# First residual image loaded into another place and earlier, and the first spectra load issued by ScalarE

## The chip, the cores and the metric

One Trainium2 chip, eight cores, one program on each. Every core works on two of the sixteen images and needs nothing from the others. The metric is the device time of the slowest core in microseconds. A kernel's time is the median of its runs.

## The reference, cut to what matters

The input is x, [16, 32, 128, 128] in f32. Two residual blocks follow each other:

```
x = x + irfft2( mix( rfft2(groupnorm(x)) ) )      # 64 x 32 low modes, a complex 32x32 matrix over channels for each
x = x + proj( v * layernorm( ifft2( fft2(q) * fft2(k) ) ) + b )   # on 8x8 patches
     q, k, v = depthwise convolutions (3x3, 7x7, 7x7) of 1x1 convolutions of groupnorm(x)
```

What the change touches lies at the seam between the two blocks. The first block's mixed spectrum goes through an inverse transform over rows, then over columns. The result is added to x: that sum is the residual x of the second block, and its mean and square give the second group norm.

## The kernel before

**Stages.** A core does stage 1 (row and column transforms, group norm) for both its images, then mixes both at once in four chunks of modes (`pe_mix`), each chunk with 4 MB of weights `Wm` in four loads. Each chunk has two halves; a half's end counts one on the semaphore `mixed`. VectorE joins real and imaginary parts into `ys` (`dve_join`, line 1356), and each chunk's `ys` is stored to a DRAM buffer `spectra` in eight pieces: six from SyncE (SP), two from GpSimd (`store_spectra`, line 529). When all 32 pieces have landed, one image's spectrum is loaded back in another layout as `Y` (line 450, 512 KB). TensorE turns `Y` into rows (`pe_rows`, line 723, 256 matmuls in four groups); ScalarE copies each group out of PSUM (`act_rows`, line 1085); TensorE makes the columns in eight pieces (`pe_cols`, line 744) and VectorE adds each piece to x (`dve_cols`, line 1366). A column piece goes to one of two PSUM banks, so piece f+2 waits for the add of piece f. Then group norm statistics, the normalized image in two f16 parts `xh` and `xl`, a rearranged copy `xs` by DMA, the 1x1 convolutions (line 775), the depthwise ones (line 785), and the rest of the second block, for image 0 and then for image 1.

**The filter tables.** TensorE also builds the depthwise filter matrices `T` from a `basis` in 16 fills (`pe_taps`, line 996). Four of them stand ahead of 18 matmuls of no use (`pe_warm`, line 938), four behind, and then `pe_rows(0)`. ScalarE and VectorE copy the fills out in turn (lines 1253, 1556).

**Orders.** Every engine's order is written out by hand; semaphores alone tie engines to each other. SP's order around the change: stores of chunks 0 to 3, each waiting for its joins; `tables` (480 KB) and `small_w` (144.5 KB); a wait until all stores have landed (`y_out`, `y_out_pool`); the load of `Y` for image 0; a wait until it has landed (`y_in`); the load of x for image 0 into `x1n`, in four quarters of 32 partitions and 512 KB (`sp_x`, line 443); a wait for the end of the mix; `basis` 2 and 3 (784 KB each); the 2 MB of `T` for v; and the load of `Y` for image 1, behind the last rows of image 0. SP's loads and stores run in queue q1, ScalarE's in q10, GpSimd's in q0; q8 brings instructions.

**Places.** `early` holds what is dead by the second block: `Wm0`, `Wm1`, `Wm2` at 0, 32 and 64 KB of each partition, `Wm3` behind, then the arrays of stage 1 and `ys`. `T` (48 KB), `xk` (51 KB), `xs` and `x1n` are laid over the same bytes from 0 on; `x1n` begins at about 135 KB, where `ys` and its neighbours are.

Of the kernel before, what the change touches and what calls it, by code (L numbers as in the profile page):

```python
# [28 lines left out]
ALU = mybir.AluOpType  # L29
# [4 lines left out]
BATCH, C, H, W = 16, 32, 128, 128  # L34
B = BATCH // NCORES
P = 128
# [5 lines left out]
BANK = 512  # L42
# [3 lines left out]
HL = 4  # L46
HQ = H // HL
PIX = HQ * W
# [3 lines left out]
PP = PS * PS  # L52
# [17 lines left out]
NCH = G * GC  # L70
# [7 lines left out]
COL_BANK = (6, 0)  # L78
# [25 lines left out]
CHUNKS = 4  # L104
QH = M1 // 4 // 2
GRP = 4
# [15 lines left out]
EARLY_T = 2 * BASIS_FILLS  # L122
T_DVE = [f for f in range(EARLY_T) if f % 2 == 1]
T_ACT = [f for f in range(T_FILLS) if f not in T_DVE]
# [99 lines left out]
def build(nc, x, x_by_row, mix_w, w1x1, taps_qk, toep_v, small_w,  # L224
          fh, gw, tables, rotate, basis, tapscale, ident, out):

    spectra = nc.dram_tensor("spectra", [2, M1 // 4, 2 * 4, B, KX * C], F32).ap()
    rows_dram = nc.dram_tensor("rows_dram", [P, 4 * BANK], F32).ap()
    ctx = ExitStack()
    with ctx:  # L230
# [3 lines left out]
        def sb(stack, name, shape, dt=F32):  # L234
            return stack.enter_context(nc.sbuf_tensor(name, shape, dt))

        bank = [ctx.enter_context(nc.psum_tensor(f"bank{i}", [P, BANK], F32)) for i in range(8)]
# [10 lines left out]


        early = ExitStack()  # L250

        Wm = [sb(early, f"Wm{n}", [P, 2, 2, GRP, K8 // 2, QH, C]) for n in range(CHUNKS - 1)]

# [58 lines left out]
        x1n = sb(ctx, "x1n", [P, PIX])  # L312
# [44 lines left out]
        mixed = sem("mixed")  # L357
# [70 lines left out]
        def settle(eng):  # L428

            eng.wait_ge(consts_in, 16 * NCONST)  # L430
# [3 lines left out]
            ch = slice(C // XQ * k, C // XQ * (k + 1))  # L434
            sp.dma_start(xt[i][:, ch, :], x_by_row[i, :, ch]).then_inc(x_in[i][k], 16)

        def sp_x(sp, b, d):

            if d:
                settle(sp)  # L440
                sp.wait_ge(x1c_made, b + d)
            for hl in range(HL):
                sp.dma_start(x1n[hl * C:(hl + 1) * C, :],
                             x[b + d].rearrange("c (l r) w -> l c (r w)", l=HL)[hl]).then_inc(x1_in, 16)

        def sp_spectra(sp, i):

            if i > 0:
                sp.wait_ge(s1_filled, 4 * i)
            sp.dma_start(Y[:, :, :], spectra[:, :, :, i].rearrange("j q m e -> (j q m) e")).then_inc(y_in, 16)  # L450

        def sp_xs(sp, b, d):

# [22 lines left out]
        def sp_body(sp, b, last):  # L476


            for u in range(UNITS):
                if u == 4 and not last:  # L480
                    sp_x(sp, b, 1)
                i = u % RING
                sp.wait_ge(qk_out, b * 16 + 2 * u + 1)
                for e in range(2):
                    own, other = 64 * e, 64 - 64 * e
                    for a, c in ((0, 32), (32, 0)):
                        sp.dma_start(KS[e][i][other + a:other + a + 32],
                                     KS[e][i][own + c:own + c + 32]).then_inc(swapped[i], 16)
                sp.wait_ge(qk_out, b * 16 + 2 * u + 2)
                for e in range(2):  # L490
                    own, other = 64 * e, 64 - 64 * e
                    sp.dma_start(QQ[e][i][other:other + 64], QQ[e][i][own:own + 64]).then_inc(swapped[i], 16)
            if not last:

                sp.wait_ge(inv_filled, b * 8 + UNITS - 2)
                sp.wait_ge(rows_out, 16)
                sp.dma_start(qks[:, free:free + 4].rearrange("p a n -> p (a n)"), rows_dram).then_inc(rows_in, 16)
                sp_xs(sp, b, 1)
            settle(sp)
            for q in range(OUT_PARTS):  # L500
                sp.wait_ge(pj_added, b * 8 + 8 // OUT_PARTS * (q + 1))
                part = slice(PIX // OUT_PARTS * q, PIX // OUT_PARTS * (q + 1))
                for hl in range(HL):
                    sp.dma_start(out[b].rearrange("c (l r) w -> l c (r w)", l=HL)[hl][:, part],
                                 x1c[hl * C:(hl + 1) * C, part]).then_inc(out_done, 16)
            if last:
                sp.wait_ge(out_done, (b + 1) * OUT_PARTS * 64)
# [13 lines left out]
        def store_spectra(eng, n, groups, stored):  # L521


            j, hf = CHUNK[n]
            eng.wait_ge(joined, 2 * n + 2)
            for g in groups:
                for q in range(2):
                    at = 32 * g + MIX * q
                    eng.dma_start(spectra[j, hf * QH + q:(hf + 1) * QH:2, :, :, g * K8 * C:(g + 1) * K8 * C].rearrange(
                        "q m b e -> (m b) q e"), ys[n][at:at + MIX, :, q].rearrange("p u k c -> p u (k c)")  # L530
                        ).then_inc(stored, 16)

        @block.sync
        def _(sp):

            sp.dma_start(fh_sb[:, :], fh).then_inc(first_in, 16)
            for i in range(B):
                for k in range(XQ):
                    sp_image(sp, i, k)
            for n in range(CHUNKS - 1):  # L540
                load_weights(sp, n)

            sp.wait_ge(s1_turned, 2 * B)
            for part in range(2):
                sp.dma_start(tq[TAPS * part:TAPS * part + TAPS, :], taps_qk).then_inc(small_in, 16)
            sp.dma_start(tapscale_sb[:, 0:1], tapscale).then_inc(small_in, 16)
            for part in range(3):
                sp.dma_start(wf[part * C:(part + 1) * C, :], w1x1).then_inc(small_in, 16)
            sp.wait_ge(s1_sqsum, B)
            load_weights(sp, CHUNKS - 1)  # L550

            sp.wait_ge(s1_col_dft, 2 * B)
            load_basis(sp, 0)
            load_basis(sp, 1)
            for n in range(CHUNKS):
                store_spectra(sp, n, range(GRP - 1), y_out)
            for dst, src in ((tables_sb, tables), (small_w_sb, small_w)):
                sp.dma_start(dst[:, :], src).then_inc(consts_in, 16)

            sp.wait_ge(y_out, CHUNKS * 2 * (GRP - 1) * 16)  # L560
            sp.wait_ge(y_out_pool, CHUNKS * 2 * 16)
            sp_spectra(sp, 0)
            sp.wait_ge(y_in, 16)
            sp_x(sp, 0, 0)

            sp.wait_ge(mixed, 2 * CHUNKS)
            for n in range(2, CHUNKS):
                load_basis(sp, n)
            sp.dma_start(T[:, 2 * C:3 * C, :, :], toep_v.rearrange("p (c t n) -> p c t n", c=C, t=2)).then_inc(toep_in, 16)
            sp_spectra(sp, 1)  # L570


            sp.wait_ge(xs_zero, 2)
            sp_xs(sp, 0, 0)

            sp.wait_ge(bt_made, 8)
            sp.dma_start(rows_dram, o_sb[:, 0].rearrange("p c n -> p (c n)")).then_inc(rows_out, 16)
            sp_body(sp, 0, False)
            sp_body(sp, B - 1, True)

# [668 lines left out]
        def act_taps(act, fills):  # L1249

            for f in fills:
                o, i = t_out(act, f)
                nc.scalar.activation(o, i, ACT.Copy, scale=1.0 / (W16 * W16)).then_inc(t_act, 1)

        @block.scalar
        def _(act):

            for dst, src in ((gw_sb, gw), (ident_sb, ident), (rotate_sb, rotate)):
                act.dma_start(dst[:, :], src).then_inc(second_in, 16)

            act.wait_ge(ones_set, 3)
            nc.scalar.activation(std_try[:, :], eps_sb[:, :], ACT.Sqrt)
            for i in range(B):
                act_stage1(act, i)
            for n in range(CHUNKS):
                if n + 1 < CHUNKS:
                    act_bd(act, n + 1)
                act_im(act, n)
            act_taps(act, [f for f in T_ACT if f < EARLY_T])
            act_rows(act, 0, rows_sb)  # L1270
            for f in range(8):
                act_x1_square(act, 0, f)
            act_taps(act, range(EARLY_T, EARLY_T + 4))
            act_xh(act, 0, 0, 0)
            act_xh(act, 0, 0, 1)
            act_taps(act, range(EARLY_T + 4, T_FILLS))
            act_rows(act, 1, rows_early)
            act.wait_ge(ones_set, 3)
            act.wait_ge(consts_in, 16 * NCONST)
            for r in PW_ACT[0]:  # L1280
                act_pw(act, 0, 0, 0, r)
            act_body(act, 0, False)
            act_body(act, B - 1, True)
# [76 lines left out]
        def dve_cols(dve, b, d, f):  # L1360

            if f == 0:
                dve.wait_ge(x1_in, b * 64 + 64 * (d + 1))
            x1 = x1n[:, f * BANK:(f + 1) * BANK]
            dve.wait_ge(s2_filled, b * 8 + 8 * d + f + 1)
            nc.vector.scalar_tensor_tensor(x1, bank[COL_BANK[f % 2]][:, :], 1.0, x1, ALU.mult, ALU.add,  # L1366
                                           accum_out=bst[:, 0, f:f + 1]).then_inc(x1_added, 1)

        def dve_x1_square(dve, i, f):
# [292 lines left out]
```

## Time and profile before

| | us |
|---|---|
| median of 3 runs | 371.87 (369.77 to 374.55) |
| profiled execution, its own time | 366.63 |
| span of its slowest core (core 4) | 364.8 |
| spans of the eight cores | 358.5 to 364.8 |
| TensorE busy on core 4 | 310.5 (85%) |
| VectorE, ScalarE, GpSimd busy | 167.4, 178.9, 45.3 |

Times inside the span are counted from its start on the core that is named, core 4 where none is. The span is the time from the first to the last instruction of a core; the execution's own time is 1.8 us longer. "Busy" TensorE counts matmuls in flight, and useless ones too. "issue" in an idle time means that the profile shows nothing that the engine waited for. PEclk is the granted TensorE clock as a share of full speed.

### The profile page before, as it was taken

The numbers are of one execution on the slowest core, as the hardware profiler recorded it, in microseconds if no ns is written. First come the engines' busy times: TensorE is split into PE (matmuls) and PEld (weight loads), VectorE is DVE, ScalarE is ACT, GpSimd is POOL, SyncE is SP. The second block draws the span as 40 slices with busy tenths as digits, with TensorE's granted clock in tenths as the row PEclk, the third lists the DMA queues.
The fourth block names the chain that finished last, engine by engine and source line by source line (L and its number), as shares of the span: only waits on it lengthen the run. The fifth ranks groups of instructions, "written<-read, shape, count | busy, mean of one in ns | idle before, by whom it ended". The sixth has DMA issues, their size and how long they took to land.

```text
span 364.8 us, 8973 instructions; the slowest of 8 cores (358.5 to 364.8 us)
## 1 busy us (share of the span) xinstructions
PE 310.5 (85%) x3910; PEld 221.4 (61%) x3910; DVE 167.4 (46%) x284; ACT 178.9 (49%) x331; POOL 45.3 (12%) x46
## 2 busy tenths in 40 slices
PE   1989878579589867999969999897899999989894
PEld 1956766369567856555665556465765576545563
DVE  1855222212025735023463457984722455375933
ACT  1564633212247935256756166571646695344431
POOL 4000001101001630000000006331003000003300
PEclk9998888858858885688879999986989999999999
DMA  6999998975798597146943400039965531300026
GB/s 168 275 363 322 340 343 311 297 192 158 163 233 302 114 186 194 29 114 146 194 99 72 160 1 2 0 69 180 193 173 125 123 91 29 89 1 3 0 70 162
DMA packets 28360, 55.50 MB, mean 152 GB/s; under 512 B 4120, under 2 KB 18584, under 8 KB 25240
## 3 DMA queue, kind: packets, MB, share of 16 engines
q1 hardware_dynamic: 27632, 54.46, 55.9%
q8 instruction: 31, 0.51, 0.6%
q10 hardware_dynamic: 432, 0.20, 0.2%
q0 software_dynamic: 256, 0.26, 0.2%
q14 instruction: 9, 0.07, 0.1%
HBM read 33.54 MB, written 6.29 MB: 109 GB/s over the span
## 4 chain that ended last, share of the span: by engine, by line
PE 55%; DMA 16%; SPq 8%; ACT 7%; DVE 5%; issue 4%; POOL 3%; DVEq 0%; ACTq 0%; POOLq 0%
PE bank L785 22%; DMA Wm<-in_mix_w 8%; PE bank L775 5%; PE bank L744 5%; SPq L458 5%; PE bank L682 4%; PE bank L877 3%; DMA xs<-xl 3%; PE bank L840 3%; POOL xl L599 3%; PE bank L695 2%; PE bank L849 2%; PE bank L723 2%; ACT xh L1111 2%; PE bank L862 2%
## 5 line engine op out<-in xcount | busy, mean ns | idle before, releaser
L785 PE MATMUL bank<-xk,T 128*64 128x256 f32 x768 | 99.7, 414 | 2.5 <-ACT xk L1127 1.7
L785 PEld LDWEIGHTS bank<-xk,T 128*64 128x64 f32 x768 | 57.2, 143 | 45.5 <-issue 12.7
L1164 ACT ACTIVATE qks<-bank 64x512 f32<-64x512 f32 x64 | 37.9, 592 | 36.9 <-PE bank L785 36.5
L1441 DVE TENSOR_TENSOR qks<-qks 128x512 f32<-128x512 f32 x32 | 20.5, 687 | 56.5 <-DMA qks<-qks 52.3
L775 PE MATMUL bank<-w,xs 96*128 96x48 f16 x1088 | 36.1, 191 | 10.6 <-DMA xs<-xl 7.4
L775 PEld LDWEIGHTS bank<-w,xs 96*128 96x128 f16 x1088 | 33.7, 101 | 14.8 <-DMA xs<-xl 7.9
L1433 DVE COPY xk<-bank 128x480 f32<-128x480 f32 (+1 forms) x52 | 30.6, 624 | 25.8 <-PE bank L775 24.4
L1127 ACT ACTIVATE xk<-bank 128x480 f32<-128x480 f32 x60 | 32.4, 572 | 16.9 <-PE bank L775 16.1
L620 POOL TENSOR_TENSOR o_sb<-o_sb,tmp 128x1024 f32<-128x1024 f32 x5 | 14.6, 2952 | 148.0 <-DVE tmp L1518 148.0
L954 PE MATMUL bank<-Wm,bd 128*32 128x128 f32 x512 | 20.5, 321 | 9.1 <-DMA Wm<-in_mix_w 5.7
L954 PEld LDWEIGHTS bank<-Wm,bd 128*32 128x32 f32 x512 | 17.6, 129 | 12.3 <-issue 12.1
L877 PE MATMUL bank<-tmp,small_w_sb 64*128 64x256 f32 x128 | 21.8, 470 | 3.4 <-DVE x1c L1465 3.0
L682 PE MATMUL bank<-fh_sb,xt 128*128 128x128 f32 x128 | 17.6, 306 | 7.9 <-DMA xt<-in_x_by_row 7.7
L682 PEld LDWEIGHTS bank<-fh_sb,xt 128*128 128x128 f32 x128 | 17.2, 221 | 8.1 <-issue 8.1
L1201 ACT ACTIVATE tmp<-bank 128x512 f32<-128x512 f32 x16 | 9.3, 596 | 24.8 <-PE bank L862 24.8
L1366 DVE SCALAR_TENSOR_TENSOR x1n<-bank,x1n 128x512 f32<-128x512 f32 x16 | 11.0, 690 | 21.2 <-DMA x1n<-in_x 13.8
L744 PE MATMUL bank<-tables_sb,qks 128*128 128x256 f32 x64 | 18.9, 451 | 1.1 <-ACT qks L1085 1.1
L1356 DVE TENSOR_TENSOR ys<-ys,bank 128x256 f32<-128x256 f32 x16 | 6.0, 418 | 29.9 <-PE bank L975 29.9
L938 PEld LDWEIGHTS bank<-ident_sb 128*128 128x128 f32 x134 | 17.3, 210 | 3.0 <-issue 2.9
L1465 DVE TENSOR_TENSOR x1c<-bank,x1c 128x256 f32<-128x256 f32 x32 | 11.9, 418 | 15.3 <-PE bank L877 15.2
L938 PE MATMUL bank<-ident_sb 128*128 128x128 f32 x134 | 18.7, 299 | 0.0
L840 PE MATMUL bank<-qks,tables_sb 128*64 128x512 f32 x64 | 17.4, 621 | 1.0 <-DVE qks L1441 1.0
(105 smaller groups left out, 377.4 us busy)
## 6 DMA issues: line engine op xcount, KB each, us to landing
Wm<-in_mix_w SPq DMA_DIRECT2D x16, 1024.0 KB, 27.9
xt<-in_x_by_row SPq DMA_DIRECT2D x8, 512.0 KB, 12.2
x1n<-in_x SPq DMA_DIRECT2D x8, 512.0 KB, 9.4
qks<-qks SPq DMA_DIRECT2D x64, 64.0 KB, 2.0
qks<-qks SPq DMA_DIRECT2D x32, 128.0 KB, 2.3
out_y<-x1c SPq DMA_DIRECT2D x32, 128.0 KB, 2.2
xs<-xh SPq DMA_DIRECT2D x12, 272.0 KB, 5.9
basis<-in_basis SPq DMA_DIRECT2D x4, 784.0 KB
```

Source lines behind the costliest of these rows:

```text
L682: last = nc.tensor.matmul(bank[f % 4][:, c * P:(c + 1) * P], xt[i][:, 4 * f + c, :], fh_sb[:, :], start=True, stop=True)
L744: last = nc.tensor.matmul(bank[COL_BANK[f % 2]][:, r * 256:(r + 1) * 256], rows_sb[q // 8][:, q % 8].rearrange("p l o -> p (l o)"), cw_sb[ ...
L775: last = nc.tensor.matmul(bank[PW_BANK[r % 4]][:, k * GC:(k + 1) * GC], xs[:, p, PS * rb:PS * rb + WR, :].rearrange("k r c -> k (r c)"), w ...
L785: last = nc.tensor.matmul(bank[to][64 * e:64 * e + 64, i * NP:(i + 1) * NP], T[:, g * GC + ch, t, :], xk[:, ch, :, t:t + PB].rearrange("p ...
L840: last = nc.tensor.matmul(bank[6 + u % 2][64 * e:64 * e + 64, :], inv_sb[:, PP * e:PP * e + PP], KS[e][u % RING], start=True, stop=True)
L877: last = nc.tensor.matmul(bank[PJ_BANK[jc % 2][s]][:, 0:NP], projw_sb[half, e * P:(e + 1) * P], tmp[jc % 2][half, :].rearrange("p (j e n) ...
L938: nc.tensor.matmul(bank[to][:, 0:P], ident_sb[:, :], ident_sb[:, :], start=True, stop=True)
L954: last = nc.tensor.matmul(mix_bank(n, half, qp)[32 * g:32 * g + 2 * MIX, k * 4 * C:(k + 1) * 4 * C], bd[n % 2][:, K8 * g + K8 // 2 * half ...
L1127: nc.scalar.activation(o, i, ACT.Copy).then_inc(pw_act, 1)
L1164: last = nc.scalar.activation(dst[e][u % RING][64 * e:64 * e + 64], bank[4 + ty][64 * e:64 * e + 64, :], ACT.Copy)
L1433: nc.vector.tensor_copy(o, i).then_inc(pw_dve, 1)
L1441: last = nc.vector.tensor_tensor(KS[e][u % RING], QQ[e][u % RING], KS[e][u % RING], ALU.mult)
```

## The change

x of image 0 gets a place of its own, `x_first`, 16 KB of each partition from 48 KB on: the upper half of `Wm1`. It lies behind `T`, under `xk`. Its first quarter is loaded by SP ahead of the stores of chunk 2, behind a wait for the end of chunk 1's mix (`mixed` 4); the other three stand behind `tables` and `small_w`. The load of `Y` for image 0 moves from SP to ScalarE, with the two waits for the stores; it stands between ScalarE's copies of the first four filter fills and those of the next four. SP then waits for the end of the mix and for `Y`, and goes on with `basis` 2 and 3. VectorE's add reads `x_first` for image 0 and writes `x1n` as before. Image 1 is loaded as before.

```
+        over_weights = ExitStack()
+        sb(over_weights, "under_x_first", [P, NCH * 2 * PP])
+        x_first = sb(over_weights, "x_first", [P, PIX])
+        over_weights.close()
...
             for n in range(CHUNKS):
+                if n == 2:
+                    sp.wait_ge(mixed, 4)
+                    load_x(sp, x_first, 0, range(1))
                 store_spectra(sp, n, range(GRP - 1), y_out)
             for dst, src in ((tables_sb, tables), (small_w_sb, small_w)):
                 sp.dma_start(dst[:, :], src).then_inc(consts_in, 16)
 
-            sp.wait_ge(y_out, CHUNKS * 2 * (GRP - 1) * 16)
-            sp.wait_ge(y_out_pool, CHUNKS * 2 * 16)
-            sp_spectra(sp, 0)
+            load_x(sp, x_first, 0, range(1, HL))
+
+            sp.wait_ge(mixed, 2 * CHUNKS)
             sp.wait_ge(y_in, 16)
-            sp_x(sp, 0, 0)
-
-            sp.wait_ge(mixed, 2 * CHUNKS)
             for n in range(2, CHUNKS):
                 load_basis(sp, n)
...
-            act_taps(act, [f for f in T_ACT if f < EARLY_T])
+            act_taps(act, [f for f in T_ACT if f < EARLY_T // 2])
+            act.wait_ge(y_out, CHUNKS * 2 * (GRP - 1) * 16)
+            act.wait_ge(y_out_pool, CHUNKS * 2 * 16)
+            load_spectra(act, 0)
+            act_taps(act, [f for f in T_ACT if EARLY_T // 2 <= f < EARLY_T])
...
-            x1 = x1n[:, f * BANK:(f + 1) * BANK]
+            x1, was = (a[:, f * BANK:(f + 1) * BANK] for a in (x1n, x1n if b + d else x_first))
             dve.wait_ge(s2_filled, b * 8 + 8 * d + f + 1)
-            nc.vector.scalar_tensor_tensor(x1, bank[COL_BANK[f % 2]][:, :], 1.0, x1, ALU.mult, ALU.add,
+            nc.vector.scalar_tensor_tensor(x1, bank[COL_BANK[f % 2]][:, :], 1.0, was, ALU.mult, ALU.add,
                                            accum_out=bst[:, 0, f:f + 1]).then_inc(x1_added, 1)
```

`load_x` issues the quarters it is given, with the same source and shape as `sp_x` did; `load_spectra` is the former `sp_spectra` without its wait.

## Rows read from the trace of the kernel before

**Rows 1.** First line of the page.

```profile
span 364.8 us, 8973 instructions; the slowest of 8 cores (358.5 to 364.8 us)
```

**Rows 2.** Chain that ended last, 70 to 116 us: start, us, what.

```profile
87.30 4.50 DMA Y<-spectra
91.94 3.98 PE bank L723 x148
95.92 3.84 issue
99.76 2.52 PE bank L723 x82
103.38 10.41 PE bank L744 x32
```

**Rows 3.** Timeline of SP, 45 to 104 us: start, us in issuing, engine, line, operation.

```profile
55.37 9.03 SPq L529 DMA_DIRECT2D spectra<-ys  x12
...
71.51 13.38 SPq L529 DMA_DIRECT2D spectra<-ys  x12
...
85.39 0.88 SPq L558 DMA_DIRECT2D small_w_sb<-in_small_w  x1
...
91.82 2.99 SPq L443 DMA_DIRECT2D x1n<-in_x  x4
94.86 0.88 SPq L512 DMA_DIRECT2D basis<-in_basis  x2
```

**Rows 4.** Windows: us, busy by engine, then PEclk, DMA share, GB/s.

```profile
75.00:80.00 5.00, 5.00 (x68) 4.32 (x60) 0.00 (x0) 1.20 (x4) 0.00 (x0) 0.50 0.85 223
80.00:84.00 4.00, 3.15 (x59) 2.54 (x58) 2.00 (x5) 0.60 (x1) 1.00 (x2) 0.78 0.33 77
86.00:88.00 2.00, 2.00 (x17) 2.00 (x17) 0.00 (x0) 0.00 (x0) 0.00 (x0) 0.81 0.91 288
92.00:94.00 2.00, 2.00 (x90) 2.00 (x94) 0.26 (x1) 0.30 (x1) 0.00 (x0) 0.81 0.00 0
94.00:104.00 10.00, 5.03 (x178) 4.55 (x173) 0.00 (x0) 3.90 (x8) 0.00 (x0) 0.71 0.99 215
```

**Rows 5.** DMA queues, 5 to 8 us: packets, MB, share of 16 engines.

```profile
q1 hardware_dynamic: 187, 0.68, 88.0%
q10 hardware_dynamic: 199, 0.09, 12.2%
```

**Rows 6.** DMA issues, 0 to 12 us: KB each, median us to landing.

```profile
gw_sb<-in_gw ACTq DMA_DIRECT2D x1, 64.0 KB, 2.7
rotate_sb<-in_rotate ACTq DMA_DIRECT2D x1, 64.0 KB, 9.4
```

**Rows 7.** DMA packets by size, 95 to 103 us, then 90 to 92 us.

```profile
DMA packets 155, 1.77 MB, mean 221 GB/s; under 512 B 47, under 2 KB 47, under 8 KB 47
...
DMA packets 77, 0.25 MB, mean 125 GB/s; under 512 B 16, under 2 KB 16, under 8 KB 77
```

**Rows 8.** Timeline, first add on core 4; rows and columns on core 2.

```profile
106.03 0.69 DVE L1366 SCALAR_TENSOR_TENSOR x1n<-bank,x1n 128x512 f32<-128x512 f32 x1 [13.77 <-DMA x1n<-in_x]
...
97.73 2.21 PE L723 MATMUL bank<-tables_sb,Y 128*32 128x64 f32 x89 [1.51 <-issue]
...
105.08 7.33 PE L744 MATMUL bank<-tables_sb,qks 128*128 128x256 f32 x24 [1.99 <-DVE x1n L1366]
```

**Rows 9.** Timeline of ScalarE: a load's issue, and the copy of fill 4.

```profile
0.74 0.40 ACTq L1259 DMA_DIRECT2D gw_sb<-in_gw  x1
...
89.99 0.60 ACT L1253 ACTIVATE T<-bank 128x512 f32<-128x512 f32 x1 [5.36 <-PE bank L996]
```

**Rows 10.** Timeline of TensorE: mix at either clock, and the second four fills.

```profile
56.65 2.31 PE L954 MATMUL bank<-Wm,bd 128*32 128x128 f32 x64
...
74.61 3.64 PE L954 MATMUL bank<-Wm,bd 128*32 128x128 f32 x64 [3.93 <-DMA Wm<-in_mix_w]
...
89.26 2.28 PE L996 MATMUL bank<-tq,basis 98*128 98x64 f16 x64
```

More of the change, by code:

```diff
@@ L435, in sp_image, with load_x, sp_x, load_spectra @@
             sp.dma_start(xt[i][:, ch, :], x_by_row[i, :, ch]).then_inc(x_in[i][k], 16)
[L437 to L450, printed above, removed]
+        def load_x(sp, to, i, quarters):
+            for hl in quarters:
+                sp.dma_start(to[hl * C:(hl + 1) * C, :],
+                             x[i].rearrange("c (l r) w -> l c (r w)", l=HL)[hl]).then_inc(x1_in, 16)
+        def sp_x(sp, b):
+            settle(sp)
+            sp.wait_ge(x1c_made, b + 1)
+            load_x(sp, x1n, b + 1, range(HL))
+        def load_spectra(eng, i):
+            eng.dma_start(Y[:, :, :], spectra[:, :, :, i].rearrange("j q m e -> (j q m) e")).then_inc(y_in, 16)
         def sp_xs(sp, b, d):
@@ L480, in sp_body @@
                 if u == 4 and not last:
-                    sp_x(sp, b, 1)
+                    sp_x(sp, b)
                 i = u % RING
@@ L569, in _ @@
             sp.dma_start(T[:, 2 * C:3 * C, :, :], toep_v.rearrange("p (c t n) -> p c t n", c=C, t=2)).then_inc(toep_in, 16)
-            sp_spectra(sp, 1)
+            sp.wait_ge(s1_filled, 4)
+            load_spectra(sp, 1)
             sp.wait_ge(xs_zero, 2)
```

## The prediction

> **What bounds the kernel now.** I read the chain of waits first, because the core's engines are busy on average while single stretches have one limit each. At the seam between the blocks the chain [rows 2] shows one thing after another with nothing beside it: the load of `Y` (4.50 us, landed at 91.80), the first part of its rows, a hole of 3.84 us marked "issue" in the middle of the rows, the rest of the rows, then 10.41 us of columns. Whatever shifts the end of the columns shifts the group norm statistics and all of the second block behind them, one for one. SP's timeline [rows 3] comes next: x is issued at 91.82, only when `Y` has landed. The windows [rows 4] give what the transfers do: nearly nothing from 80 to 84 us (77 GB/s) and nothing from 92 to 94, then, while x runs, a DMA share of 0.99 at only 215 GB/s. The first add's row [rows 8] says that VectorE had waited for x until 106.03, 2.65 us after the columns began at 103.38.
>
> So x is late, but not by much. The change makes it early. The question is what it pushes aside: `Y`, which is on the chain for its whole 4.50 us.
>
> **The change part by part.** The sum is made against the profiled execution (366.63 us, of which the span of core 4 is 364.8 [rows 1]); the median of the runs, 371.87, is 5.2 above it, and I carry the difference over unchanged.
>
> *The first quarter (512 KB, ahead of chunk 2's stores).* SP is done with chunk 1's stores at 64.40 (55.37 plus 9.03) and then waits for chunk 2's joins until 71.51 [rows 3], so it has 7 us to issue one more load. The wait for `mixed` 4 is over by then, since chunk 2's mix starts at 56.65 [rows 10]. In its queue the quarter stands behind weights and basis and ahead of chunk 2's stores. It moves at x's 215 GB/s in 2.4 us, around 78 to 81 us, and the stores behind it have the nearly idle stretch of 80 to 84 us to catch up, before chunk 3's last store has been issued (71.51 plus 13.38, 84.89 [rows 3]). I cost it at 0; with that cover gone it is +2.4.
>
> *Quarters 2 to 4 (1.573 MB) against `Y`.* This is the term that decides. They are issued from 86.27 (`small_w`'s start 85.39 plus 0.88 [rows 3]). For x before, more than 2.2 us passed from the issue at 91.82 to the first bytes, as the window to 94 is empty [rows 3, 4]; so they flow from about 88.5. `Y` is issued at 87.30 as now, as ScalarE has nothing to do then: its next copy starts at 89.99 after 5.36 us of idleness, and one of its load issues takes 0.40 us [rows 9]. Both therefore reach the engines at about the same time, from two queues.
>
> How two queues share is seen at the kernel's start: from 5 to 8 us q1 moved 187 packets and q10 199, though q10's carried 0.45 KB each and q1's 3.6 [rows 5]. The queues take turns packet by packet, whatever the size. ScalarE's 64 KB loads pay for it: the first lands after 2.7 us, the third after 9.4 [rows 6]. x goes in packets of 16 KB (1.77 MB in the 108 packets that are not tiny), `Y` in 4 KB ones (0.25 MB in 61) [rows 7]. Three quarters are 96 packets, six for each of 16 engines; `Y` is 128, eight each. With turns of one packet `Y` needs eight turns, and by then all six of x's have gone. `Y`'s last byte then waits for nearly everything: 1.573 MB at 215 GB/s, 7.3 us, and its own 0.524 MB at 288 (the rate of 86 to 88 us, when the tables move [rows 4]), 1.8 us; from 88.5 that is 97.6. `Y` lands about 0.5 later (4.50 less 1.8 of bytes and 2.2 ahead of the first), at 98.1 instead of 91.8: **+6.3**. Ends: if all 2.1 MB run at 288, 7.3 us, +4.5; if `Y`'s eight packets go in one turn behind one quarter (2.4 us), 88.5 + 2.4 + 1.8 + 0.5 = 93.2, +1.4. I take +6.3, from the row that shows two such queues side by side.
>
> The Trainium skill (DMA: Bandwidth & Descriptors, "Queues, rings and completion order") says that an engine takes turns between its queues by packets of some 9 to 17 descriptors. If `Y`'s eight transfers on an engine are one such packet, the sum has the +1.4 just worked out; that is the second case below.
>
> *x on time.* The add of piece 0 could start one column piece after 103.38, at the earliest 104.4, instead of 106.03, but at that clock TensorE was itself no faster: core 2, whose clock was up, shows the plain price, TensorE idle for 1.99 us at piece 2 until the first add was made [rows 8]. Between 0.3 and 2.0: I take **-1.5**.
>
> *The hole in the rows.* 3.84 us on core 4, 1.51 on core 2 [rows 2, 8]; it falls at the same matmul on both, at a time when x fills the engines. I read it as instructions that arrive late behind x's packets. In the changed kernel x has gone when the rows start, and `basis`, whose loads follow x's in SP's order [rows 3], is issued as soon as `Y` has landed, so the engines are not empty either. Between 0 and -3.84; I take **-1.3**, nearer to core 2's hole than to none.
>
> The Trainium skill (Runtime: NRT & Kernel Launch, "Instruction fetch mechanics") says that code is fetched ahead in blocks of 256 instructions and that this is mostly hidden. By it the hole would not answer to the transfers, this term would be 0 and the sum 1.3 higher; the trace shows a hole of 3.84 us that nothing else explains.
>
> *TensorE's clock.* Now TensorE is at work until the second four fills end (89.26 + 2.28 [rows 10]) and idles some 0.4 us before the rows. In the changed kernel it idles from 91.5 to 98.1. After the 3.93 us in which the mix waited for weights, the granted clock was 0.50, the lower level of 1.2 GHz, from 75 to 80 us, and 64 mix matmuls took 3.64 us, not 2.31 [rows 4, 10]. The rows may thus run at the lower level. Upper price: 6.5 us of rows by 3.64/2.31, +3.7. But the 82 matmuls behind the hole, at a lower mean clock, took 31 ns each against 27 for the 148 ahead of it [rows 2], +1.0 over 256, and the columns, now after the hole, would have the clock back. I take **+0.5**.
>
> *The rest.* Two fills of ScalarE stand behind the new wait; they start at 89.99 anyway, after it has ended at 87.3, so 0. `basis` 2 and 3, the 2 MB of `T` and image 1's `Y` are issued some 3 us later, without 2 MB of x ahead of them: 0. VectorE reads another place of the same size: 0.
>
> Sum: 6.3 - 1.5 - 1.3 + 0.5 = +4.0, or 370.6 in the profiled execution and **376 us** at the median: 1.1% slower, below what a measurement of this kernel tells from no change, about 2%.
>
> **The rivals.**
> *Forecast (0.60).* `Y` shares turns with x, lands 4.5 to 6.5 us later, and the gains give back a third to a half of it: 373 to 379.
> *Second: `Y` slips through (0.22).* It goes in larger turns or starts ahead of x, +1.4. x then still runs during the rows, so the hole stays, and the columns gain 1.5: 0 to within 1 us, 372. For it: `Y`'s bytes may start sooner after the issue than x's. Against it: rows 5 show turns of single packets.
> *Third: slower by more than 2% (0.13).* TensorE's idle stretch costs the clock: the rows at the lower level for all of 6.5 us, +3.7 in place of +0.5, upon `Y`'s +6.3 and with the hole unshortened: 6.3 - 1.5 + 3.7 = +8.5, 380.4. For it: 3.93 us of idleness were enough in the mix, and here it is 6.6. Against it: behind the hole, the matmuls of the rows were hardly slower. It decides if the rows take over 9 us without their hole.
> *Fourth: a clear gain (0.05).* `Y` as early as now, no hole and x on time: 0 - 3.84 - 1.5 = -5.3, 366.6. It needs x's quarters to leave the engines to `Y`, which no row shows.
>
> **How the numbers follow.** The likeliest case gives 376. The range of 369.5 to 380.5 takes in the second case with 2 us of spread between medians below it, and the third up to its worked price. Faster by over 2% (below 364.4) only in the best of the fourth case and by spread: 0.03. Slower by over 2% (above 379.3): most of the third case and the forecast's upper tail, 0.12. Within: 0.85.
>
> **What would show it.** In the changed profile: a first quarter that moves ahead of 82 us, with chunk 3's last store landed near 87; `Y` issued by ScalarE near 87.3 and landing after 96, with q10's and q1's packets in equal numbers while both run (if it lands by 94, the second case holds); no wait of VectorE for x; a hole in the rows of under 3 us; the clock during the rows at 0.8 or 0.5. The prediction is wrong if the columns end before 113.8 on core 4.

## The result and the profile after

The changed kernel is slower: 379.82 us at the median of 4 runs (378.57 to 383.79), beside 370.82 for the kernel before. The ratio is 1.0266, with a 95% interval of 1.0209 to 1.0323; it compares the means of the fast executions, without the slow ones of 383.79 and, before, 374.55. The prediction was 376 us and gave "slower by over 2%" a chance of 0.12. The time lies in the range only because the range took in the third rival's price, which did not come; the loss of 9.0 us is more than twice the 4.0 forecast.

The page's first line for the changed kernel:

```profile
span 376.8 us, 8974 instructions; the slowest of 8 cores (364.8 to 376.8 us)
```

That slowest core is now core 3. The chain of waits there (start, us, what) is to be read beside [rows 2]. Line 729 is the rows' (723 before), 750 the columns' (744).

```profile
88.29 14.67 DMA Y<-spectra
103.10 4.74 PE bank L729 x167
...
111.30 2.65 PE bank L729 x89
...
115.04 10.21 PE bank L750 x32
```

The load of `Y` takes 14.67 us where it took 4.50, and the rest of the chain has about its old lengths. The timeline of the same core shows the issues, and what TensorE and VectorE waited for (in brackets: us idle before, and the releaser):

```profile
86.15 1.19 SPq L566 DMA_DIRECT2D tables_sb<-in_tables  x1
87.38 0.43 SPq L566 DMA_DIRECT2D small_w_sb<-in_small_w  x1
87.85 2.17 SPq L444 DMA_DIRECT2D x_first<-in_x  x3
88.29 0.35 ACTq L455 DMA_DIRECT2D Y<-spectra  x1
...
103.10 4.74 PE L729 MATMUL bank<-tables_sb,Y 128*32 128x64 f32 x167 [10.40 <-DMA Y<-spectra]
...
111.30 2.61 PE L729 MATMUL bank<-tables_sb,Y 128*32 128x64 f32 x89 [3.46 <-issue]
...
117.23 0.69 DVE L1376 SCALAR_TENSOR_TENSOR x1n<-bank,x_first 128x512 f32<-128x512 f32 x1 [23.81 <-PE bank L750]
```

TensorE idles 10.40 us for `Y`, and the hole in the rows is still there (3.46 us). VectorE's first add waits for the columns and no longer for x, as the change meant it to. The DMA queues from 88 to 93 us, and then from 94 to 100 us (packets, MB, share of 16 engines), show where `Y` was:

```profile
q1 hardware_dynamic: 312, 1.03, 84.2%
...
q1 hardware_dynamic: 89, 0.95, 74.1%
q10 hardware_dynamic: 87, 0.36, 27.9%
```

In the first 4.7 us after its issue nothing of `Y` moved. Then the two queues took turns, 89 packets against 87. Of the 89, 31 are under 512 B; the 58 others, of 16 KB, carried nearly three times the bytes of `Y`'s 87. Where packets can be linked end to start, the order on an engine of this core is mostly two packets of x, then one of `Y` and one of q1 in turn, and the tiny ones have a turn of their own.

One core is one sample, so the table has the mean of all eight cores of each profiled execution, worked out from each core's timeline (us from the core's start; the hole is the longest gap between two matmuls of the rows):

| | before | changed | difference |
|---|---|---|---|
| last half of the mix starts | 73.95 | 75.09 | +1.14 |
| issue of `Y` | 86.29 | 87.46 | +1.17 |
| issue of `Y` to first matmul of the rows | 4.63 | 13.76 | +9.13 |
| hole in the rows | 2.35 | 2.92 | +0.57 |
| rows without the hole | 6.91 | 7.07 | +0.16 |
| last row to end of the last add | 12.06 | 11.20 | -0.86 |
| end of the last add | 112.24 | 122.41 | +10.17 |
| first matmul of the 1x1 convolution | 129.37 | 140.45 | +11.08 |
| span | 361.95 | 372.79 | +10.84 |

The loss is complete at the last add (+10.17); what comes later adds less than 1 us. These two executions are 13.0 us apart by their own times (366.63 and 379.64), the medians 9.0, so terms of 1 us or less are not firm.

### The profile page after: what moved, and what is told of

Its sections match the earlier page's. It is cut to its first block, busy times and chain, and to the rows that moved or that the text cites. A ratio compares the mean times of both kernels' runs of the same rounds, so it can differ in the third digit from the quotient of the medians.

```text
span 376.8 us, 8974 instructions; the slowest of 8 cores (364.8 to 376.8 us)
## 1 busy us (share of the span) xinstructions
PE 311.9 (83%) x3910; PEld 224.3 (60%) x3910; DVE 167.5 (44%) x284; ACT 179.4 (48%) x331; POOL 45.8 (12%) x46
## 4 chain that ended last, share of the span: by engine, by line
PE 54%; DMA 19%; SPq 7%; ACT 7%; DVE 5%; issue 4%; POOL 3%; DVEq 0%; ACTq 0%; POOLq 0%
PE bank L791 22%; DMA Wm<-in_mix_w 8%; PE bank L781 6%; PE bank L688 5%; PE bank L750 5%; SPq L463 4%; DMA Y<-spectra 4%; DMA xs<-xl 4%; PE bank L846 3%; POOL xl L605 3%; PE bank L883 3%; PE bank L701 2%; PE bank L729 2%; ACT xh L1117 2%; PE bank L855 2%
## 5 line engine op out<-in xcount | busy, mean ns | idle before, releaser
L781 PE MATMUL bank<-w,xs 96*128 96x48 f16 x1088 | 38.2, 196 | 11.8 <-DMA xs<-xl 8.6
L781 PEld LDWEIGHTS bank<-w,xs 96*128 96x128 f16 x1088 | 36.0, 105 | 15.7 <-DMA xs<-xl 9.3
L688 PE MATMUL bank<-fh_sb,xt 128*128 128x128 f32 x128 | 18.6, 320 | 7.9 <-DMA xt<-in_x_by_row 7.9
L729 PE MATMUL bank<-tables_sb,Y 128*32 128x64 f32 x512 | 13.6, 287 | 13.9 <-DMA Y<-spectra 10.4
L688 PEld LDWEIGHTS bank<-fh_sb,xt 128*128 128x128 f32 x128 | 18.4, 235 | 7.9 <-issue 7.9
L883 PE MATMUL bank<-tmp,small_w_sb 64*128 64x256 f32 x128 | 18.8, 417 | 4.9 <-DVE x1c L1475 4.4
L729 PEld LDWEIGHTS bank<-tables_sb,Y 128*32 128x32 f32 x512 | 12.9, 186 | 14.5 <-issue 14.4
L1151 ACT ACTIVATE o_sb<-o_sb,small_w_sb 128x256 f32<-128x256 f32 x28 | 14.5, 589 | 7.1 <-DVE o_sb L1501 5.7
```

The lines of the kernel that those rows point to most:

```text
L688: last = nc.tensor.matmul(bank[f % 4][:, c * P:(c + 1) * P], xt[i][:, 4 * f + c, :], fh_sb[:, :], start=True, stop=True)
L729: last = nc.tensor.matmul(bank[ROW_BANK[f]][32 * s:32 * s + 32, o * 64:(o + 1) * 64], Y[:, :, 8 * f + o], eh_sb[:, s * 64:(s + 1) * 64], s ...
L781: last = nc.tensor.matmul(bank[PW_BANK[r % 4]][:, k * GC:(k + 1) * GC], xs[:, p, PS * rb:PS * rb + WR, :].rearrange("k r c -> k (r c)"), w ...
L883: last = nc.tensor.matmul(bank[PJ_BANK[jc % 2][s]][:, 0:NP], projw_sb[half, e * P:(e + 1) * P], tmp[jc % 2][half, :].rearrange("p (j e n) ...
```

## The experiments

**The theory**, called turns: `Y` is late because x's quarters take turns with it, packet for packet. **Rivals**: a load from ScalarE's queue is slow by itself; the first quarter ahead of the stores delays `Y`; the engines divide bytes evenly, whatever the packets. All means below are over eight cores, as in the table.

### ScalarE's issue alone

The kernel before, with nothing but the issuer of `Y` changed:

```
-            sp.wait_ge(y_out, CHUNKS * 2 * (GRP - 1) * 16)
-            sp.wait_ge(y_out_pool, CHUNKS * 2 * 16)
-            sp_spectra(sp, 0)
             sp.wait_ge(y_in, 16)
             sp_x(sp, 0, 0)
...
+            act.wait_ge(y_out, CHUNKS * 2 * (GRP - 1) * 16)
+            act.wait_ge(y_out_pool, CHUNKS * 2 * 16)
+            sp_spectra(act, 0)
...
```

> The kernel before with one part of the change: ScalarE issues the load of Y; x is loaded as before, into x1n, behind the landing of Y. Theory 'turns' (Y is late in the changed kernel because x's quarters share the engines with it): Y starts the rows 4.6 us after its issue, as before (mean of the cores 4.63), and the time is that of before within 1%. Rival 'queue' (a load from ScalarE's queue is slow by itself): the rows start 13 us or more after the issue, as in the changed kernel (13.76), and the time is 2 to 3% above before.

369.99 us; ratio to before 0.9972 (0.9937 to 1.0008). The rows start 4.97 us after the issue. Timeline of its slowest core:

```profile
88.43 0.34 ACTq L450 DMA_DIRECT2D Y<-spectra  x1
92.74 2.96 SPq L443 DMA_DIRECT2D x1n<-in_x  x4
92.86 3.97 PE L720 MATMUL bank<-tables_sb,Y 128*32 128x64 f32 x167 [0.92 <-DMA Y<-spectra]
```

The queue is not at fault.

### Three quarters behind `Y`

```
-            load_x(sp, x_first, 0, range(1, HL))
-
-            sp.wait_ge(mixed, 2 * CHUNKS)
             sp.wait_ge(y_in, 16)
+            load_x(sp, x_first, 0, range(1, HL))
+
+            sp.wait_ge(mixed, 2 * CHUNKS)
```

> The changed kernel with quarters 2 to 4 of x issued only when Y has landed; the first quarter and ScalarE's load of Y stay. 'Turns': the rows start 4.6 us after the issue of Y, not 13.8; x's three quarters land some 2.4 us sooner than the four did before, so VectorE's first add comes 1.5 us after the columns start, not 2.9; time 0 to 2 us below before. 'Queue': rows still 13 us after the issue, 379 to 380. 'Stores' (it is the first quarter ahead of the stores that costs): Y is issued 1.2 us later than before and the time is 1 to 2 us above before.

370.58 us; 1.0006 (0.9969 to 1.0042). The rows start 4.91 us after the issue, the first add comes 1.66 us after the first column matmul (2.91 before, 1.79 in the changed kernel). Timeline of its slowest core:

```profile
86.43 0.33 ACTq L455 DMA_DIRECT2D Y<-spectra  x1
91.29 1.26 SPq L444 DMA_DIRECT2D x_first<-in_x  x3
91.41 3.95 PE L729 MATMUL bank<-tables_sb,Y 128*32 128x64 f32 x167 [1.59 <-DMA Y<-spectra]
...
104.71 0.69 DVE L1376 SCALAR_TENSOR_TENSOR x1n<-bank,x_first 128x512 f32<-128x512 f32 x1 [14.17 <-PE bank L750]
```

Three loads moved by one line of SP's order take the whole loss away. This run and the one before it show that the loss is x beside `Y`. The hoped-for gain did not come with it: x is on time, but `Y` is issued 1.1 us later than before (87.41), and that eats it.

### One queue, `Y` first

SP issues `Y`, then the three quarters with no wait between:

```
-            load_x(sp, x_first, 0, range(1, HL))
-
+            sp.wait_ge(y_out, CHUNKS * 2 * (GRP - 1) * 16)
+            sp.wait_ge(y_out_pool, CHUNKS * 2 * 16)
+            load_spectra(sp, 0)
+            load_x(sp, x_first, 0, range(1, HL))
...
```

> The changed kernel with the load of Y back on SP, behind its waits for the stores, and quarters 2 to 4 issued right behind it in the same queue, without a wait for its landing. 'Turns': in one queue nothing overtakes Y, so the rows start 4.6 to 5.5 us after the issue, x has landed ahead of the first column, VectorE's first add comes 1.5 us after the columns start; the hole in the rows stays at 2 to 4 us, as x runs beside them; time 1 to 3 us below before. If the engines instead share their time among all that is outstanding, whatever the queue, Y lands 10 us or more after its issue and the time is near the changed kernel's.

374.9 us; 1.0114 (1.0068 to 1.016): a miss. The rows start 6.83 us after the issue, 2.2 later than in the kernel before, and the hole grows to 3.56. `Y` was issued 2.2 us later as well (88.46), with a later end of the mix. So even behind `Y` in its own queue, x costs it some 2 us. From `Y`'s first packet to its last 4.24 us pass (2.80 before), and a packet of it takes 0.31 us on the mean (0.22 before, 0.23 in the two runs above). Why they are slower was not tried. It is far from the 13.76 of two queues.

### One queue, x first

```
             load_x(sp, x_first, 0, range(1, HL))
 
+            sp.wait_ge(y_out, CHUNKS * 2 * (GRP - 1) * 16)
+            sp.wait_ge(y_out_pool, CHUNKS * 2 * 16)
+            load_spectra(sp, 0)
...
```

> The changed kernel with Y's load issued by SP, in x's queue behind the three quarters. 'Turns': with eight packets against six, Y in a queue of its own ended behind nearly all of x anyway, so standing behind x in one queue costs little more: rows start 11 to 14 us after the issue of Y, time 376 to 382. If ScalarE's own queue had spared Y anything, the rows start over 16 us after the issue.

379.57 us in a single run. `Y` is issued at 89.63, behind SP's issue of x, and the rows start 11.75 us later, at 101.38; in the changed kernel they start at 101.22. A queue of its own spared `Y` nothing: with eight turns to take against six, it ends behind x either way.

### Smaller packets

Each of the three quarters in four loads of 4 KB for each partition:

```
-            load_x(sp, x_first, 0, range(1, HL))
+            for cut in range(4):
+                part = slice(PIX // 4 * cut, PIX // 4 * (cut + 1))
+                for hl in range(1, HL):
+                    sp.dma_start(x_first[hl * C:(hl + 1) * C, part], ...[hl][:, part]).then_inc(x1_in, 16)
...
```

> The changed kernel with quarters 2 to 4 cut into pieces of 4 KB for each partition, twelve loads in place of three, same bytes and same places. 'Turns' of one packet each: Y's eight packets on an engine now wait for eight of x's 4 KB packets instead of six of 16 KB, so Y's bytes take about 5 us instead of 8.4 and the rows start 8 to 10 us after the issue; time 3 to 5 us below the changed kernel. Rival 'bytes' (the engines divide their time evenly between the queues, or serve all that is outstanding at one rate): the size of the packets changes nothing, rows 13 us or more after the issue, time as the changed kernel within 1%.

375.94 us; 1.0138 (1.0092 to 1.0183). The rows start 7.82 us after the issue, just under the 8 to 10 expected; on the slowest core:

```profile
84.80 8.17 SPq L571 DMA_DIRECT2D x_first<-in_x  x12
87.25 0.34 ACTq L455 DMA_DIRECT2D Y<-spectra  x1
...
95.72 4.47 PE L733 MATMUL bank<-tables_sb,Y 128*32 128x64 f32 x167 [6.53 <-DMA Y<-spectra]
```

The same bytes in packets of a quarter of the size, and `Y` is 6 us earlier. That speaks against an even division of bytes. It is not a clean test: twelve issues take SP 8.17 us where three took 2.17, so x is also offered more slowly, and no run separates the two. But the changed kernel's own bytes, 0.95 MB against 0.36 from 94 to 100 us, are no even division either.

### All four quarters behind the tables

```
-                if n == 2:
-                    sp.wait_ge(mixed, 4)
-                    load_x(sp, x_first, 0, range(1))
...
-            load_x(sp, x_first, 0, range(1, HL))
+            load_x(sp, x_first, 0, range(HL))
```

> The changed kernel with the first quarter of x moved to the other three, behind the tables. Question: whether the quarter ahead of chunk 2's stores is what makes Y's issue 1.2 us later than before (87.46 against 86.29, with the last half of the mix starting at 75.1 against 73.95 us). If it is: the last half of the mix starts near 73.9 and Y is issued near 86.2; Y then has eight of x's packets to take turns with instead of six, so its rows start 15 to 16.5 us after the issue, and the time is the changed kernel's plus 0 to 2 us. If the quarter does nothing there: last half near 75, Y's issue near 87.4, time 2 to 3 us above the changed kernel's.

380.68 us; 1.0251 (1.0195 to 1.0306), near the changed kernel's 1.0266. The last half of the mix starts at 73.33, `Y` is issued at 85.61, the rows start 14.97 us later. The earlier issue and the longer sharing cancel.

Over all profiles, the last half of the mix starts at 74.5 to 75.9 in the six with a quarter ahead of chunk 2's stores and at 73.3 to 74.8 in the seven without one. The means, 75.15 and 74.0, differ as the second rival says, but the two sets overlap; some 1 us for the first quarter is likely and not shown.

### No load beside the rows

The changed kernel with `basis` and `T` behind the last rows:

```
             sp.wait_ge(y_in, 16)
+            sp.wait_ge(s1_filled, 4)
             for n in range(2, CHUNKS):
                 load_basis(sp, n)
             ...
-            sp.wait_ge(s1_filled, 4)
             load_spectra(sp, 1)
```

> The changed kernel with basis 2 and 3 and T issued only when the last rows of image 0 are made, so that no load runs beside the rows. Theory: the hole in the rows (2.92 us on the mean of the cores) is TensorE's instructions late behind the loads' packets; then it shrinks to under 1 us and the rows take 7 us in all, not 10. Rival: the hole belongs to TensorE's own code and stays at 2 to 3 us. Time: the changed kernel's less 0 to 2 us.

373.34 us at the median of two runs, 6.5 us below the changed kernel where 0 to 2 were expected: a miss in size. The rows are one piece of 256 matmuls on every core, and take 6.45 us in place of 9.99. That is 3.5 us; `Y` was also 1.3 us earlier (12.47 us from its issue to the rows).

```profile
101.62 6.77 PE L729 MATMUL bank<-tables_sb,Y 128*32 128x64 f32 x256 [9.31 <-DMA Y<-spectra]
108.51 0.79 SPq L517 DMA_DIRECT2D basis<-in_basis  x2
```

The hole belongs to the loads that run beside the rows. The profile shows no releaser for it, but the packets do. In q8, which brings instructions, one packet of 16 KB falls beside the rows on every core. In the ten kernels with a hole it starts 2.9 to 6.6 us after the first row, and the matmul behind the hole starts 1.35 to 1.7 us after the packet's end on all 80 cores. In the three without, this run and the last two below, it starts 1.1 to 2.4 us after the first row and has ended 1.3 to 2.3 us ahead of the same matmul. So the loads make TensorE's instructions late, and TensorE goes on when they have come. The Trainium skill (Runtime: NRT & Kernel Launch, "Instruction fetch mechanics") says that fetching code is mostly hidden; holes of 2.3 to 3.6 us (means of the kernels) with loads and none without differ from that here, and the measurement decides.

### Where a quarter may stand

Behind chunk 2's stores and ahead of chunk 3's, with the other three behind `Y` (as in the second experiment):

```
-                if n == 2:
+                if n == 3:
```

> Quarters 2 to 4 behind Y's landing, and the first quarter between the stores of chunk 2 and those of chunk 3, where the transfers are nearly idle (77 GB/s from 80 to 84 us in the kernel before). If the quarter ahead of chunk 2's stores delayed the end of the mix, that is gone: last half of the mix near 73.9, Y issued near 86.3, x on time, time 1 to 2 us below before. If not, it is as the variant with the quarter ahead of chunk 2: the time of before within 0.5%.

368.98 us; 0.9948 (0.9915 to 0.9981): 1.8 us below the kernel before, a gain smaller than the 2% that counts as a change here. Its profile does not show where the gain arises: the last add ends at 112.18, before at 112.24, though in an execution 4.2 us below the median of that kernel (366.63 against 370.82). The last half of the mix starts at 73.51, `Y` is issued at 86.67, the rows start 4.94 us later, the first add 1.79 us after the first column matmul.

```profile
74.40 0.42 SPq L444 DMA_DIRECT2D x_first<-in_x  x1
87.68 0.33 ACTq L455 DMA_DIRECT2D Y<-spectra  x1
91.25 1.26 SPq L444 DMA_DIRECT2D x_first<-in_x  x3
91.37 4.43 PE L729 MATMUL bank<-tables_sb,Y 128*32 128x64 f32 x167 [2.01 <-DMA Y<-spectra]
...
99.00 2.62 PE L729 MATMUL bank<-tables_sb,Y 128*32 128x64 f32 x89 [3.20 <-issue]
```

Three variants of it have `basis` and `T` behind the rows, with one, two or three quarters in that place; where there are two or three, the rest waits for the second group of rows (`s1_filled` 2).

```
+            sp.wait_ge(s1_filled, 2)
             load_x(sp, x_first, 0, range(2, HL))
...
+            sp.wait_ge(s1_filled, 4)
             for n in range(2, CHUNKS):
                 load_basis(sp, n)
```

> The variant with one quarter between the stores of chunks 2 and 3 and the rest behind Y's landing, but with basis 2 and 3 and T behind the last rows. Theory: any load beside the rows makes the hole, and x's three quarters still run there; the hole stays at 2 to 3 us (2.40 in that variant) and the time within 0.5% of it. Rival: it was basis, right behind the rows' start, that made the hole; then it falls below 1 us and the time by 2 us.

369.52 us; 0.9985 (0.9952 to 1.0017), hole 2.34: x's quarters beside the rows are enough to make it.

> Two quarters between the stores of chunks 2 and 3; the other two behind the second of the four groups of rows; basis and T behind the last rows. Theory: no load runs beside the first rows, so there is no hole (under 0.7 us) and the rows take 6.5 to 7.5 us; two quarters (4.9 us) stand in the idle stretch and cost Y's issue at most 1 us; the last two land at or up to 2 us behind the first column piece. Time 1.5 to 4 us below before. Rival: two quarters ahead of chunk 3's stores delay them by 2 us or more and the gain is gone: time within 1 us of before.

373.31 us; 1.0109 (1.0038 to 1.0181): a miss. The hole is gone, but `Y` is issued at 90.46 and x is late again: the first add comes 4.2 us after the first column matmul. On the slowest core:

```profile
94.82 0.33 ACTq L455 DMA_DIRECT2D Y<-spectra  x1
98.78 4.53 PE L730 MATMUL bank<-tables_sb,Y 128*32 128x64 f32 x167 [7.44 <-DMA Y<-spectra]
102.56 0.80 SPq L444 DMA_DIRECT2D x_first<-in_x  x2
103.60 2.28 PE L730 MATMUL bank<-tables_sb,Y 128*32 128x64 f32 x89 [0.29 <-issue]
...
110.28 0.69 DVE L1377 SCALAR_TENSOR_TENSOR x1n<-bank,x_first 128x512 f32<-128x512 f32 x1 [18.21 <-DMA x_first<-in_x]
```

> As the variant with two and two, but three quarters between the stores of chunks 2 and 3 and one behind the second group of rows. Theory: 7.3 us of x no longer fit the idle stretch, Y's issue comes 1.5 to 3 us later than in the kernel before (86.3); no hole, x on time for the columns; time 0 to 2 us below before, above the variant with two and two. Rival: the stretch holds three as well; then it is the faster of the two.

370.97 us; 1.0012 (0.9981 to 1.0042). No hole, x on time (first add 1.46 us after the first column matmul), but `Y` is issued only at 93.09, 6.8 us later than before and not the 1.5 to 3 expected. From the last join to the issue of `Y` it is 6.05 us in the kernel before, then 6.5 and 7.5 with one quarter ahead of chunk 3's stores (the two variants with one), 8.9 with two, 11.6 with three. One quarter in the idle stretch costs 0.4 to 1.4 us; the second adds another 1.5 and the third 2.7, about the time of its transfer, 2.4 us by x's rate in [rows 4].

## Why the prediction was wrong, step by step

The mechanism was named and was right: x made early takes turns with `Y`, which is on the chain. The forecast fell short on sizes, and in one place, the hole, on the sign.

- **Quarters 2 to 4 against `Y`, +6.3: the step that failed.** It measured +9.13. Turns of single packets are as the step had them (89 against 87, where [rows 5] has 187 against 199). What it had too small is the start and the length of the sharing, on the mean of the eight cores by their packets. The step let x flow 1.2 us after the issue of `Y`; the first packet of the three quarters came after 2.0, behind the tables in its own queue. From there to `Y`'s last packet the step had 9.1 us (7.3 and 1.8); it was 10.95. x's 96 packets took what it gave them (1.18 us each, 7.1 us on 16 engines), but `Y`'s took 0.31 us each where they had taken 0.22, 2.5 us in place of 1.8, and the other 1.4 us are mostly engines without work (all 16 were busy for 0.90 of the 10.95 us on the mean). Together that is 0.8 and 1.9 of the missing 2.8 us. `Y`'s own first packet came 4.4 us after its issue (1.4 before), but that is no further loss: `Y` ends behind x either way. Core 3 was among the latest: from 86 to 88 us hardly anything moved, as the tables were issued at 86.15, and at 93 nothing of `Y` had moved. The windows there (PEclk, DMA share and GB/s at the end):

```profile
86.00:88.00 2.00, 2.00 (x17) 2.00 (x16) 0.42 (x1) 0.00 (x0) 0.00 (x0) 0.81 0.19 44
88.00:92.00 4.00, 4.00 (x68) 3.98 (x67) 0.32 (x1) 0.60 (x1) 0.00 (x0) 0.81 0.72 196
94.00:98.00 4.00, 0.00 (x0) 0.00 (x0) 0.00 (x0) 0.00 (x0) 0.52 (x2) 0.57 1.02 215
98.00:100.00 2.00, 0.00 (x0) 0.00 (x0) 0.00 (x0) 0.00 (x0) 0.00 (x0) 0.50 1.03 223
```

- **The first quarter, 0.** `Y` was issued 1.17 us later. The stores behind the quarter did catch up (5.26 us from the last join to the issue, 6.05 before), as the step said; the mix itself ended later. Whether the quarter did that stays open.
- **x on time, -1.5.** VectorE waits for x no more, and the stretch from the last row to the last add shrank by 0.86, inside the bounds.
- **The hole, -1.3.** It grew by 0.57. The cause was read rightly, as the run without loads beside the rows and the packets of q8 show, but `basis`, issued when `Y` lands, is enough to keep it: the step saw that and still counted on a gain.
- **The clock, +0.5.** The granted clock fell to 0.50, the lower level of 1.2 GHz, after TensorE had gone idle, as foreseen; the rows without their hole took 7.07 us where they took 6.91, +0.16, and the third rival's +3.7 did not come. But the rows had not run at full clock before either: over the first 167 matmuls it was 0.59 to 0.63 on seven cores, and 0.81 on core 4 alone. The price of the lower level is better read from these 167. On core 4 before, at 0.81, they took 23.8 ns each (below), on core 3 of the changed kernel, at 0.50, 28.4: +1.2 over 256. The prediction took 148 and 82 matmuls from [rows 2], where 167 and 89 ran; its +1.0 for these 256 comes out at +1.1 with the right counts.

```profile
91.94 3.98 PE L723 MATMUL bank<-tables_sb,Y 128*32 128x64 f32 x167 [0.41 <-DMA Y<-spectra]
```

- **The rivals.** `Y` did not slip through. Slower by over 2% came true, but not by the mechanism that this rival gave: the clock was not its cause. The second case, larger turns for `Y`, fell with the 89 packets against 87. The Trainium skill (DMA: Bandwidth & Descriptors, "Queues, rings and completion order") has turns of some 9 to 17 descriptors; here the trace shows turns of one packet each, and the measurement decides.

With the terms as measured the sum at the last add is 1.17 + 9.13 + 0.57 + 0.16 - 0.86 = +10.17.

## What to carry to other kernels

A load that is early but not urgent may cost more than a late one, if it shares the engines with a load that is on the chain: a second issuing engine protects neither. Ask what else will be in flight when the urgent load is issued, and count packets, not bytes: six packets of 16 KB on an engine turned 4.6 us into 13.8. Put the early load into a stretch that the windows show to be idle, no more of it than that stretch holds, and the rest behind the landing of the urgent one; that was the order of the run at 368.98 us.

## What the runs showed of the hardware

- Loads that ran beside the 256 row matmuls made TensorE's instructions late: a pause of 2.35 us before, 2.92 in the changed kernel, ended 1.35 to 1.7 us after a 16 KB packet of q8 had come. There was none in the three kernels that kept transfers away from the first rows.
- Two queues with loads in flight took turns of one packet, whatever its size: 89 against 87, with 16 KB and tiny packets in one queue and 4 KB in the other.
- A load issued in one queue ahead of another is not untouched by it: with x right behind it, `Y` took 6.83 us to the first matmul, not 4.63.
- After 10.40 us of idleness TensorE ran the rows at a granted clock of 0.50, in 28.4 ns for a matmul of 128x64, against 23.8 at 0.81: 1.2 times the time, where the clock is 1.6 times lower.
